# Grouped ZCA with residual on one core: products of 448 columns, scale moved onto the matrix, new order of the engines

### Which function is being tuned?

```python
def _zca_forward(x, weight, bias, groups=16):
    xf = transpose(x, (1, 0, 2, 3)).reshape(C, M)          # M = 32 * 3136
    xg = (xf - mean(xf, axis=1)).reshape(16, 8, M)
    cov = einsum('gim,gjm->gij', xg, xg) / M + 1e-4 * eye(8)
    e, v = eigh(cov)
    proj = einsum('gik,gk,gjk->gij', v, rsqrt(e), v)       # cov ** -0.5, 8 x 8 a group
    xw = einsum('gij,gjm->gim', proj, xg).reshape(C, M)
    return xw * weight + bias
# _gn: group norm over 32 groups of 4 channels, per sample, eps 1e-5
out = x + _zca_forward(_gn(x), weight, bias)
```

### Which lines change?

- `apply` works in products of 448 columns: 14 banks a group, seven units of two. Unit 3 holds the last bank of tile 0 and the first of tile 1, so its finish is two instructions of 448 columns, and the other six are of 896.
- The matrix is `scale` on the diagonal plus the whitening entries times the channel weight; `finish` no longer multiplies. `spread_in`, its product in hop V and its copy are gone; instead the weights of all groups are laid on columns once, at the start (`w_row`).
- `mean_of_rows` is one product of two columns, and DVE adds the two (a new reduction in `centre`).
- All ticks are set anew.

```diff
-BANK = 392
-PARTS = TILES * HW // (2 * BANK)
+
+BANK = 448
+BANKS = HW // BANK
+PARTS = TILES * BANKS // 2
+OUTS = [(s, lo, min(lo // 2 * 2 + 2, BANKS * (s + 1))) for s in range(TILES) for lo in (([0, 2, 4, 6], [7, 8, 10, 12])[s])]
+TILE_OUTS = len(OUTS) // TILES
...
-ROWS, DEV, VAR, VAREPS, SCALED, DR, Y_SET, STAT_OPS = 2, 3, 6, 7, 10, 13, 14, 15
+ROWS, DEV, VAR, VAREPS, SCALED, DR, Y_SET, STAT_OPS = 2, 3, 6, 7, 10, 13, 15, 16
...
 MATRIX_STEPS = 4
 
...
+Y_POOL = {0: 6, 2: 17, 4: 47}
+Y_ACT = {1: 17, 3: 49, 5: 68}
+H_AT = [25, 38, 47, 57, 64, 72]
+L_AT = [7, 47, 51, 61, 61, 63]
+T_AT = [41, 50, 66, 76, 79, 86]
+GRAM_AT = [50, 54, 69, 74, 84, 93]
+MASK_AT = 98
+SUM_AT = 101
+HOP_AT = [105, 107, 114, 115, 117, 123, 129, 131, 134, 138, 141, 145, 149, 156, 158, 164, 168, 169, 177]
+HOP_READ_AT = [106, 110, 112, 120, 122, 124, 133, 134, 141, 143, 144, 149, 152, 157, 166, 168, 170, 173, 179]
+APPLY_AT = [187, 200, 207, 213, 227, 240, 243]
+FINISH_AT = [201, 208, 218, 229, 234, 242, 251]
...
-        spread_in = sb("spread_in", [P, 2, TILES, CG])
-        spread = sb("spread", [P, TILES, CG])
+        w_row = sb("w_row", [P, GROUPS, CG])
...
-        s_spread = small(160, 176, P)
         s_root = small(176, 184, P)
+        s_scaled = small(184, 192, P)
...
-        s_mu = ps_stat[:, 8:9]
+        s_mu = ps_stat[:, 8:10]
+        mu = ps_stat[:, 10:11]
...
-                nc.vector.tensor_tensor(y_add[:, i], y_shift[:], s_mu.broadcast_to([P, TILES]),
+                nc.vector.tensor_reduce(mu, s_mu, AX.X, ALU.add).then_inc(stat_step, 1)
+                dve.wait_ge(stat_step, STAT_OPS * g + Y_SET - 1)
+                nc.vector.tensor_tensor(y_add[:, i], y_shift[:], mu.broadcast_to([P, TILES]),
...
-                    ins = nc.vector.tensor_scalar(fin_add[:, i, s:s + 1], s_mu, scale[:, i, s:s + 1], base[:, s:s + 1],
...
-                for s in range(TILES):
-                    nc.vector.tensor_scalar(spread_in[:, g % 2, s], id8w[:, g], y_mul[:, g % STAT_RING, s:s + 1], None,
-                                            ALU.mult)
                 dve.wait_ge(gram_masked, g + 1)
                 nc.vector.tensor_reduce(g_red[:, g % 2], g_masked[:].rearrange("p (n i) -> p i n", i=CG),
...
-                    nc.vector.tensor_copy(spread[:], s_spread[e].rearrange("p (s c) -> p s c", s=TILES)).then_inc(
-                        a_step, 1)
                     nc.vector.scalar_tensor_tensor(out=res[:, e], in0=s_v[e], scalar=-0.5, in1=k_("eye15", CG),
                                                    op0=ALU.mult, op1=ALU.add).then_inc(res_copied, 1)
                 if k == HOP_ROOT:
                     dve.wait_ge(solve_mm[e], hop_done)
+                    whole = s_entries[e].rearrange("p (s c) -> p s c", s=TILES)
+                    if g == 0:
+                        dve.wait_ge(w_scaled, 2)
+                    nc.vector.tensor_tensor(s_scaled[e], s_root[e], w_row[:, g], ALU.mult).then_inc(a_step, 1)
                     dve.wait_ge(a_step, MATRIX_STEPS * g + 1)
-                    whole = s_entries[e].rearrange("p (s c) -> p s c", s=TILES)
-                    nc.vector.tensor_tensor(whole, spread[:], s_root[e].unsqueeze(1).broadcast_to([P, TILES, CG]),
-                                            ALU.mult).then_inc(a_step, 1)
-                    dve.wait_ge(a_step, MATRIX_STEPS * g + 2)
-                    nc.vector.tensor_tensor(whole, whole, k_("id8").unsqueeze(1).broadcast_to([P, TILES, CG]),
-                                            ALU.add).then_inc(a_step, 1)
+                    for s in range(TILES):
+                        nc.vector.scalar_tensor_tensor(out=whole[:, s], in0=k_("id8"),
+                                                       scalar=scale[:, g % STAT_RING, s:s + 1], in1=s_scaled[e],
+                                                       op0=ALU.mult, op1=ALU.add).then_inc(a_step, 1)
                     dve.wait_ge(a_step, MATRIX_STEPS * g + 3)
...
+            def read_weight_rows():
+                dve.wait_ge(wb_product, 2)
+                nc.vector.tensor_copy(w_row[:], s_w_row.rearrange("p (g c) -> p g c", c=CG)).then_inc(w_scaled, 1)
...
-                s, q = divmod(u, PARTS // TILES)
                 if u == 0:
                     act.wait_ge(stat_step, STAT_OPS * (g + 1))
                 i = PARTS * g + u
                 act.wait_ge(applied, i + 1)
-                px = slice(2 * BANK * q, 2 * BANK * (q + 1))
-                nc.scalar.activation(ring[:, g % RING, s, px].rearrange("p (a b) -> p a b", a=2),
-                                     ps_apply[:, i % 2 * 2:i % 2 * 2 + 2, 0:BANK],
-                                     ACT.Identity, bias=fin_add[:, g % STAT_RING, s:s + 1],
-                                     scale=scale[:, g % STAT_RING, s:s + 1]).then_inc(out_ready, 1)
+                for s, lo, hi in OUTS:
+                    if lo // 2 == u:
+                        at, n = i % 2 * 2 + lo % 2, hi - lo
+                        px = slice(BANK * (lo - BANKS * s), BANK * (hi - BANKS * s))
+                        nc.scalar.activation(ring[:, g % RING, s, px].rearrange("p (a b) -> p a b", a=n),
+                                             ps_apply[:, at:at + n, 0:BANK],
+                                             ACT.Identity, bias=fin_add[:, g % STAT_RING, s:s + 1]).then_inc(out_ready, 1)
...
-                s, q = divmod(u, PARTS // TILES)
                 i = PARTS * g + u
                 if u == 0:
                     pe.wait_ge(a_step, MATRIX_STEPS * (g + 1))
                 if i >= 2:
-                    pe.wait_ge(out_ready, i - 1)
-                for b in range(2):
-                    px = slice((2 * q + b) * BANK, (2 * q + b + 1) * BANK)
-                    ins = product(ps_apply[:, i % 2 * 2 + b, 0:BANK], a_t[:, g % 2, s], ring[:, g % RING, s, px])
+                    before, v = divmod(i - 2, PARTS)
+                    pe.wait_ge(out_ready, len(OUTS) * before + sum(lo // 2 <= v for _, lo, _ in OUTS))
+                for b in (2 * u, 2 * u + 1):
+                    s, q = divmod(b, BANKS)
+                    ins = product(ps_apply[:, i % 2 * 2 + b % 2, 0:BANK], a_t[:, g % 2, s],
+                                  ring[:, g % RING, s, q * BANK:(q + 1) * BANK])
                 ins.then_inc(applied, 1)
...
-                for s in range(TILES):
-                    ins = product(s_mu, k_("every"), dr[:, s:s + 1], s == 0, s == TILES - 1)
-                ins.then_inc(stat_mm, 1)
+                product(s_mu, k_("every"), dr[:]).then_inc(stat_mm, 1)
...
                 if k == HOP_V:
-                    product(s_spread[e], k_("bmask"), spread_in[:, e].rearrange("p s c -> p (s c)"))
                     product(s_v[e], z, tz[:, e])
                     ins = product(s_zx[e], z, k_("expand", CG))
...
             pe.wait_ge(wb_ready, 1)
+            product(s_w_row, k_("bmask"), id8w[:].rearrange("p g c -> p (g c)")).then_inc(wb_product, 1)
```

38 lines of the change are left out of this document (15 added, 23 removed).

### What does the profiler show before the change?

How to read it: one execution, slowest core, us unless ns; L and a number is a source line. 1 busy time by engine, 2 the same in 40 slices (tenths; PEclk the granted TensorE clock), 3 DMA queues, 4 the chain that set the end, 5 groups by cost and what they waited for, 6 DMA issues and landing times.

```text
span 400.5 us, 8571 instructions
## 1 busy us (share of the span) xinstructions
PE 339.3 (85%) x3202; PEld 214.2 (53%) x3202; DVE 314.5 (79%) x869; ACT 313.8 (78%) x449; POOL 287.9 (72%) x148
## 2 busy tenths in 40 slices
PE   0114366999999999999999999999999999998891
PEld 0013345666656566656565666565656666554450
DVE  2679999899999999999999999999999984531100
ACT  1065565689999999999999999898989898954572
POOL 0059979978888888889898888888888888820000
PEclk9999999999999999999999999999999999999997
DMA  7999999923999999999999999988993535354667
GB/s 224 278 305 293 295 285 291 291 50 142 292 318 314 320 306 313 304 298 316 313 300 297 297 309 315 301 281 292 319 321 121 181 118 180 124 200 160 211 204 279
DMA packets 18890, 103.72 MB, mean 259 GB/s; under 512 B 6432, under 2 KB 6432, under 8 KB 14752
## 3 DMA queue, kind: packets, MB, share of 16 engines
q1 hardware_dynamic: 18848, 103.18, 80.3%
HBM read 51.77 MB, written 51.38 MB: 258 GB/s over the span
## 4 chain that ended last, share of the span: by engine, by line
PE 80%; DVE 8%; POOL 4%; SPq 3%; issue 2%; ACT 1%; DMA 1%; DVEq 0%
PE ps_apply L557 48%; PE ps_small L557 15%; PE ps_gram L557 13%; PE ps_stat L557 4%; POOL hl_ring L322 3%; DVE bn L338 3%; DVE t_ring L395 3%; SPq L278 2%; DMA wb<-in_L_conv_bias_dram 1%; DVE spread_in L405 1%; ACT tz L530 1%; POOL ring L314 1%; DVE pp L424 0%; ACT hl_ring L511 0%; ACT ring L520 0%
## 5 line engine op out<-in xcount | busy, mean ns | idle before, releaser
L322 POOL TENSOR_TENSOR hl_ring<-ring,hl_ring 128x1024 f16<-128x1024 f32 (+1 forms) x96 | 230.8, 2415 | 41.2 <-ACT hl_ring L511 41.2
L557 PE MATMUL ps_apply<-ring,a_t 128*128 128x392 f32 x512 | 202.2, 520 | 0.0
L520 ACT ACTIVATE ring<-ps_apply,fin_add,scale 128x784 f32<-128x784 f32 x128 | 127.4, 995 | 16.6 <-PE ps_apply L557 16.5
L338 DVE BATCH_NORM_STATS2 bn<-ring 128x6 f32<-128x448 f32 x224 | 128.9, 602 | 8.8 <-DMA ring<-in_x_dram 8.8
L511 ACT CAST hl_ring<-ring 128x1024 f16<-128x1024 f32 (+1 forms) x96 | 129.1, 1371 | 6.7 <-POOL ring L314 3.6
L395 DVE STREAM_TRANSPOSE t_ring<-hl_ring 128x1024 f32<-128x1024 f32 (+1 forms) x96 | 119.2, 1242 | 2.9 <-POOL hl_ring L322 2.8
L557 PEld LDWEIGHTS ps_apply<-ring,a_t 128*128 128x128 f32 x512 | 87.3, 190 | 43.3 <-ACT ring L520 2.7
L557 PE MATMUL ps_gram<-t_ring 128*128 128x64 f16 x1568 | 68.5, 200 | 10.8 <-DVE t_ring L395 10.8
L314 POOL TENSOR_SCALAR ring<-ring,y_mul,y_add 128x1024 f32<-128x1024 f32 (+1 forms) x48 | 57.9, 1212 | 23.5 <-DVE y_add L382 23.5
L499 ACT ACTIVATE ring<-ring,y_add,y_mul 128x1024 f32<-128x1024 f32 (+1 forms) x48 | 59.9, 1249 | 7.9 <-DVE y_add L382 7.9
L557 PEld LDWEIGHTS ps_gram<-t_ring 128*128 128x128 f16 x1568 | 58.2, 102 | 14.0 <-DVE t_ring L395 11.3
(11 more groups left out here) (59 smaller groups left out, 199.7 us busy)
## 6 DMA issues: line engine op xcount, KB each, us to landing
ring<-in_x_dram SPq DMA_DIRECT2D x256, 196.0 KB, 4.3
out_dram<-ring SPq DMA_DIRECT2D x128, 392.0 KB, 4.9
cst<-const_dram SPq DMA_DIRECT2D x1, 380.0 KB
wb<-in_L_conv_weight_dram SPq DMA_DIRECT2D x1, 0.5 KB
wb<-in_L_conv_bias_dram SPq DMA_DIRECT2D x1, 0.5 KB
```

Of the source, the lines that this page charges most:

```text
L322: nc.gpsimd.tensor_tensor(hl[:, :, 0], ring[:, g % RING, s, px], hl[:, :, 1], ALU.subtract).then_inc(l_ready, 1)
L338: nc.vector.bn_stats(bn[:, g % 2, s, c, :], ring[:, g % RING, s, c * BN:(c + 1) * BN]).then_inc(bn_done, 1)
L520: nc.scalar.activation(ring[:, g % RING, s, px].rearrange("p (a b) -> p a b", a=2), ps_apply[:, i % 2 * 2:i % 2 * 2 + 2, 0:BANK], ACT.Iden ...
L557: return nc.tensor.matmul(out_, lhsT, rhs, start=start, stop=stop, skip_group_check=True)
```

### How long did it take before?

| | |
|---|---|
| median of three timed runs | 403.22 us |
| profiled execution, its own time | 402.31 us |
| its span | 400.5 us |
| mean granted clock of TensorE | 0.994 |
| PE, DVE, ACT, POOL busy | 339.3, 314.5, 313.8, 287.9 us |

### Did it help?

The kernel now needs 1.6% less time.

The changed kernel takes 396.65 us in the median of four executions (395.53 to 397.89); the kernel before took 403.12 beside it (402.53 to 403.56). The ratio is 0.984 with a 95% interval of 0.980 to 0.988. Forecast were 396.5 us. The profiled execution took 397.69 us with a span of 395.8, against 402.31 and 400.5.

A forecast was written before the change was run, and what follows sets the result against it. PE's own work was taken to set the 20.65 us round. Thirteen rounds at -0.40 (-5.2), start -0.9 and end -0.7 make -6.8 from 403.22: 396.4, rounded to 396.5 us; range 391.0 to 400.8.

The forecast's parts named there:

- Columns, -0.22: PE's `apply` units: seven of 448 columns take 11.94 us against 12.16, from 0.053 us fixed per instruction; -0.22 a round.
- the rival on columns: PE's `apply` products: the cost above the columns' time is proportional, so larger products give nothing; 399.8 us, chance 0.07.
- `dr`, -0.18: PE's `dr` products: one product takes 0.25 us where the pair took 0.43; -0.18 a round, between -0.11 and -0.19.
- Hop V, -0.20: Solver's hop V on PE without the `spread_in` product: 0.88 us instead of 1.09, about -0.2 a round.
- The order, +0.20: ACT's solver reads, thinly covered in the round's second half: PE waits behind `var`; +0.2 a round, ends 0 and +1.2.
- the walk: ACT and PE timed from hop T: ACT reaches the read behind `var` at 9.70 us, PE waits 0.1 to 0.2.
- The start, -0.9: Before PE's first unit: held-up `spread_in` goes, POOL binds next; first unit 74.7 instead of 75.64, ends -3.5 and +1.0.
- The end, -0.7: Groups 13 to 15: about -0.3 each in two, and seven shorter-summed units in the last; -0.7 us in all.
- everything coming off: Rival: ACT early everywhere, hop V's full 0.33, start bound by DVE; 389 us, half of it 393; chance 0.20 below 393.5.
- the slow one: Rival: ACT late at four reads under covariance pieces, PE's added waits past 0.6 us a round; 409.5 us, chance 0.08.

The follow-up runs named there:

- its three variants with a fast second unit: Changed kernel with POOL's first low part later, 394.39 us; that plus idle products in the first solve, 393.90; changed kernel with first row statistics later, 395.86.
- the columns alone: Kernel before with only 448-column products, seven units at the old ticks, the one ahead of hop T dropped: 448.3 us, ratio 1.109.
- the first run of the old order: Changed kernel with the tables of the kernel before, the unit at tick 228, ahead of hop T, dropped: 425.96 us, ratio 1.055.
- the one with `spread_in` later: Kernel before with its two `spread_in` instructions moved behind the reduction that makes `g_red`: 403.29 us, ratio 0.999.
- The two runs with a badly placed gap: Old tables without the unit between the last WV hop and T: kernel before with 448 columns, 448.3 us; changed kernel, 425.96 us.
- The diagonal alone: Kernel before with only `scale` put on the matrix's diagonal, no `spread_in`, 392 columns, old order: 395.37 us, ratio 0.980.

### Why the prediction came out right

The forecast was 396.5 and the time 396.65, and the mechanism (PE's own work comes off the round, POOL binds the start) was right. That the two lie 0.15 us apart is luck. No execution took 396.65: it lies between two pairs, and the same program's median is 395.36 in the next series. And errors cancelled: the rounds gave 13 * 0.09 = 1.2 us more than forecast, while in the traced execution the start gave 1.05 less and something not foreseen behind the first unit took 2.3 back. By its own steps:

1. **Columns, -0.22: -0.14.** The unit is 1.70, as worked out (1.71), so the fixed 0.053 us an instruction is shown by a second size, and the rival on columns falls. The 2.5 ns of the Trainium skill's "TensorE: Matmul & The Clock Gate", section Back-to-back issue gap, do not hold for these products. But eight units before did not take 8 * 1.52 = 12.16 us. Summed from start to next start over a round they took 12.02, since the unit ahead of `dr` takes only 206.90 - 205.48 = 1.42 and some of the others 1.51. PE before the change, that unit, and the last WV hop for step 3:

```profile
205.48 1.58 PE L557 MATMUL ps_apply<-ring,a_t 128*128 128x392 f32 x4
...
212.94 0.20 PE L557 MATMUL ps_small<-pp,wv 16*8 16x8 f32 x2
```

   Seven units after take 11.94, of which 0.06 is the wait for `pp`, so 11.88 of their own. The mis-sized term is the number of units taken at the full price.
2. **`dr`, -0.18: right.** 0.43 to 0.25. DVE's reduction costs nothing, in the new order and, beside the diagonal, in the old one. With `spread_in` left in, 0.11 of the gain is lost.
3. **Hop V, -0.20: right.** From the last WV hop to `tz,zz`, without the unit of 1.52, it was 215.53 - 212.94 - 1.52 = 1.07 and is 0.88, with the bare read of `zz` and the `g_red` products under the next one: -0.19.
4. **The order, +0.20: +0.06, and at another place.** This is the step that failed. It rested on "ACT's load does not change". A finish of 896 columns was taken for 1.01 us; with the scale operand it would have been 0.98, and without it, as the changed kernel has it, it takes 0.89. From the read of `tz` to the read behind `var` ACT was walked at 9.47 us; it takes 9.43 with the operand (193.92 to 203.35) and 9.24 without (193.62 to 202.86). With it PE waits 0.14 there, without it nothing. What PE does wait, 0.06 for DVE's `pp` behind the fifth unit, the walk did not have. No row of before shows a finish without the operand; the price stood only in the Trainium skill's "ScalarE: Activation LUTs", section What ACT_TABLE_LOAD costs, which I had not weighed.

   The sum is -0.14 - 0.18 - 0.19 + 0.06 = -0.45, measured -0.49; the products behind `tz,zz` in hop V and the next hop give another 0.03. The forecast was -0.40.
5. **The start, -0.9: within the scatter.** POOL's group was walked at 19.4 us and takes 19.33 (24.55 to 43.88) and 19.42 (to 63.30). The first unit was forecast for 74.7 and comes at 74.67 in one trace and at 75.79 in the other, so the start gives -1.0 or +0.15. POOL's wait was 1.51, walked 1.4, and its price is shown by undoing it.
6. **Not foreseen: the second unit at half speed.** From the first unit to the third the two traces of the changed kernel take 9.5 and 9.7 us, its three variants with a fast second unit 7.1 to 7.3; with 392 columns it is 7.8 and 8.0 against 5.9 to 6.1. So it costs 1.7 to 2.6 us, more than the 1.2 that the rounds had brought beyond the forecast. Of the twelve traces with steady rounds (all but the columns alone and the first run of the old order) five have it, the kernel before with `dr` alone and the one with `spread_in` later among them, so it isn't a property of the new products. What sets the moment at which PE goes from half to full speed I could not settle: neither the order in the start nor products in the idle places controls it surely. The twelve traces also bear on the two groups of executions, 395.5 and 397.8. The five traced executions with a slow second unit took 1.6 to 3.3 us longer than the fastest execution of their own kernel, the seven without it 1.1 at the most. So that it makes the two groups is likely; it isn't proved, since only one execution of a program has a trace.
7. **The end, -0.7: right**, -1.2 less one round of 0.49.

Of the rivals, everything coming off would have needed a start bound by DVE; the slow one needed 0.6 us of waits a round, and PE has 0.06 more than before. The two runs with a badly placed gap have waits of 1.4 and 1.55 us a round, and a price that no rival had: the lower clock behind them.

What the forecast didn't ask is which part does the work. The diagonal alone gives 0.980, with `dr` 0.974; the 448 columns and their new tables add nothing measurable to these: they bring 0.14 us a round, 1.8 in all, and the early low part on POOL costs 1.6 to 2.7 in the start. With POOL's order put back the changed kernel is level with the two parts (0.977 and 0.974, their intervals overlap).

### What carries over to other kernels?

Taking out an instruction that covers a read gives its time back in waits, so price a smaller number of larger products only together with the slot that falls empty: in the wrong slot the saving of 0.14 us a round became a loss of 43 us. When an operand goes off an instruction, re-price the instruction on its own engine before walking that engine's lateness. When several edits come together, run the cheapest subset too: two of the four parts here, in the old order, beat the whole.
